# Local attention: the softmax row sums move from the scalar engine's accumulator to a vector reduction

**Trace summary.** How to read it: one execution, slowest core, us unless ns; L and a number is a source line. 1 busy time by engine, 2 the same in 40 slices (tenths; PEclk the granted TensorE clock), 3 DMA queues, 4 the chain that set the end, 5 groups by cost and what they waited for, 6 DMA issues and landing times. The chain is left out here.

```text
span 1321.3 us, 29306 instructions
## 1 busy us (share of the span) xinstructions
PE 1181.3 (89%) x10690; PEld 683.2 (52%) x10690; DVE 973.7 (74%) x1945; ACT 908.6 (69%) x2461; POOL 657.9 (50%) x860
## 2 busy tenths in 40 slices
PE   3999988999986488898999999986799989899988
PEld 2677754677753253333333333331477766577755
DVE  7888745778756968689899999852677755677845
ACT  2888834788831466785878778885588863688852
POOL 4887638777613246311011331133777736777821
PEclk9999989999987767898999999997899999899989
DMA  7111100111100000000000100000011100011101
GB/s 238 26 34 33 34 1 5 33 33 27 32 1 4 1 2 2 2 2 2 1 2 1 65 2 2 2 2 1 15 32 33 34 17 1 21 33 34 26 18 32
DMA packets 22036, 29.34 MB, mean 22 GB/s; under 512 B 5117, under 2 KB 13159, under 8 KB 21639
## 3 DMA queue, kind: packets, MB, share of 16 engines
q1 hardware_dynamic: 21831, 27.35, 8.3%
q0 software_dynamic: 64, 0.13, 0.1%
HBM read 9.97 MB, written 1.05 MB: 8 GB/s over the span
## 5 line engine op out<-in xcount | busy, mean ns | idle before, releaser
L1338 DVE TENSOR_REDUCE arena<-banks 128x1 f32<-128x512 f32 (+3 forms) x640 | 343.8, 602 | 52.6 <-PE banks L1746 28.6
L990 ACT ACTIVATE arena<-banks 128x512 f32<-128x512 f32 (+3 forms) x640 | 294.3, 544 | 76.7 <-PE banks L1774 76.0
L801 ACT ACTIVATE arena<-banks,arena 128x128 f32<-128x128 f32 x512 | 228.5, 475 | 0.5
L596 POOL TENSOR_TENSOR arena<-arena,nhalf 128x16 f32<-128x16 f32 x64 | 187.4, 2928 | 5.3
L1746 PE MATMUL banks<-arena 64*128 64x512 bf16 (+3 forms) x640 | 175.8, 373 | 11.3 <-DVE arena L1338 4.2
L1774 PE MATMUL banks<-arena 64*128 64x512 bf16 (+3 forms) x640 | 170.0, 365 | 16.1 <-DMA arena<-arena 8.5
L733 POOL TENSOR_SCALAR_AFFINE_SELECT arena<-arena 128x128 f32<-128x128 f32 x256 | 70.3, 292 | 210.7 <-ACT arena L990 206.6
L1790 PE MATMUL banks<-arena 128*16 128x512 f32 (+3 forms) x1280 | 152.8, 550 | 1.9 <-POOL arena L733 1.5
L1774 PEld LDWEIGHTS banks<-arena 64*128 64x128 bf16 x640 | 47.0, 94 | 154.6 <-ACT arena L990 120.6
L1104 DVE TENSOR_REDUCE arena<-banks 128x8 f32<-128x1024 f32 x64 | 78.4, 1226 | 57.5 <-PE banks L1394 57.5
L1052 DVE TENSOR_TENSOR arena<-banks,arena 128x512 f32<-128x512 f32 x128 | 88.1, 689 | 34.6 <-ACT arena L791 17.1
(11 more groups left out here) (177 smaller groups left out, 2424.9 us busy)
## 6 DMA issues: line engine op xcount, KB each, us to landing
arena<-arena SPq DMA_DIRECT2D x124, 128.0 KB, 2.4
arena<-c_rot SPq DMA_DIRECT2D x1, 2048.0 KB, 8.8
wqkv<-L_ffn_wqkv SPq DMA_DIRECT2D x2, 768.0 KB, 6.3
arena<-c_rot SPq DMA_DIRECT2D x1, 1536.0 KB, 8.8
xm<-L_attn_x SPq DMA_DIRECT2D x2, 512.0 KB, 4.9
arena<-arena SPq DMA_DIRECT2D x64, 3.0 KB
out<-xm SPq DMA_DIRECT2D x4, 256.0 KB, 2.3
w<-L_ffn_w SPq DMA_DIRECT2D x2, 341.0 KB
```

Of the source, the lines that this page charges most:

```text
L596: nc.gpsimd.tensor_tensor(rn[:, (n + 1) % 4], ss[:, (n + 1) % 4], nhalf[:, 0:16], ALU.pow).then_inc(s_qk_rnorm, 1)
L801: last = sc.activation(prob[:, r, p, :], psum[5 + r][:, p * P:(p + 1) * P], ACT.Exp, bias=nm[:, n % 2, r, p:p + 1], scale=rn[:, n % 4, 2 * ...
L990: sc.activation(pb[:, n % 8, 0:w], psum[psB[n % 3]][:, 0:w], ACT.Exp).then_inc(s_b_exp, 1)
L1338: ve.tensor_reduce(mpart[:, 4 * CH[ch][0] + h, k, c:c + 1], psum[ring_bank[ev, n]][:, 0:w], AX.X, ALU.max).then_inc(s_a_max, 1)
```

**Old kernel.**

| | before |
|---|---|
| median of 3 runs | 1323.98 us (1320.93 to 1325.39) |
| profiled execution, its own time | 1323.03 us |
| its span | 1321.3 us |
| TensorE (PE) busy | 1181.3 us, 89% |
| VectorE (DVE) busy | 973.7 us, 74% |
| ScalarE (ACT) busy | 908.6 us, 69% |
| GpSimd (POOL) busy | 657.9 us, 50% |
| L801 exponentials | x512, 228.5 us |
| L801 accumulator reads | x512, 113.5 us |

**Computes.**

```python
q = l2norm(q) * qs
k = l2norm(k) * ksc
q, k = rotary_xpos(q, k)
...
sim = jnp.einsum('bhwid,bhwjd->bhwij', bq, bk)
...
sim = jnp.where(mask, -jnp.finfo(sim.dtype).max, sim)
attn = jax.nn.softmax(sim, axis=-1)
out = jnp.einsum('bhwij,bhwjd->bhwid', attn, bv)
```

**Modification.** The exponentials no longer write a sum. VectorE reduces all eight squares of `prob` in one instruction at the head of the next step, ahead of the reciprocal; ScalarE waits for that before it writes `prob` again.

```diff
+        s_p_sum = sem("p_sum")
...
                     last = sc.activation(prob[:, r, p, :], psum[5 + r][:, p * P:(p + 1) * P], ACT.Exp, bias=nm[:, n % 2, r, p:p + 1],
-                                         scale=rn[:, n % 4, 2 * p + r:2 * p + r + 1], accum_out=sm[:, n % 2, r, p:p + 1])
+                                         scale=rn[:, n % 4, 2 * p + r:2 * p + r + 1])
...
                 if 0 <= n < T:
                     act.wait_ge(s_score_max, K + 1)
+                    if K > 0:
+                        act.wait_ge(s_p_sum, K)
                     exps(n, 0).then_inc(s_exp0, 1)
...
                 if 0 <= n - 1 < T:
                     dve.wait_ge(s_exp1, K)
+                    ve.tensor_reduce(sm[:, (n - 1) % 2].rearrange("p r c -> p (r c)"), prob[:].rearrange("p r c k -> p (r c) k"), AX.X, ALU.add).then_inc(s_p_sum, 1)
+                    dve.wait_ge(s_p_sum, K)
                     ve.reciprocal(rs[:, (n - 1) % 2], sm[:, (n - 1) % 2]).then_inc(s_p_recip, 1)
```

**Forecast.** The prediction took TensorE to bound the steady tiles, with gains only where it waits for exponentials. From 1324 us it took 10 us gained and added 1.5 us lost in the first layer: 1315.5 us, range 1306 to 1325 us.

**Outcome.** Faster: a run takes 0.52% less time than it did.

The changed kernel takes 1316.57 us (median of 7 runs, 1313.65 to 1319.1); the kernel before takes 1323.98 us beside it (7 runs). The ratio is 0.9948, 95% interval 0.9931 to 0.9965: 0.5% faster, about 7 us. The profiled execution took 1316.29 us, its span is 1314.6 us.

The account below looks back on a forecast made before the run.

Parts of the forecast that it names:

- Steady tiles are bound by TensorE and keep their period: Steady tiles: TensorE busy for all of a 40 us stretch at full clock, so the period should stay.
- The sum costs 1.2 us on VectorE and fits into its idle time: VectorE, each tile: 1.21 us for 1024 columns and about 0.1 us more, within 1.7 us idle per 8.6 us period.
- The row maxima start 0.4 us later, and the shorter exponentials give that back: VectorE's row maxima, behind the sum: some 0.4 us later, recovered by shorter exponentials before the first transpose.
- An exponential with its read costs 0.43 us, without it 0.26 us: ScalarE's exponentials: 0.17 us saved for each, 0.7 us for half a tile, 1.4 us for a tile.
- The first tile gives 1.4 us, the second 0.4 us, the last 0.7 us or more: Each layer's tiles where transposes wait for exponentials: some 2.5 us for each of four layers, 10 us gained.
- The first layer loses 1 to 2 us, because its tables fill VectorE's list: First layer: the sum delays the first half's row maxima by 1.3 us; VectorE's list becomes about as long as the period.
- The sum: 1324 - 10 + 1.5: Whole kernel: 1324 us less 10 us gained plus 1.5 us lost in the first layer, about 1315.5 us.
- The strongest way to a slower kernel, the delay reaching TensorE in every tile: All 64 tiles: row maxima's 0.4 us delay reaches TensorE, ending at 1339 us; slower by over 0.3% had chance 0.14.

**Why the prediction was right, and which term was mis-sized.**

Main cause: without the accumulator reads the exponentials of a tile take 0.73 us less, and TensorE waits for exponentials only in the first two tiles and the last tile of each of the four layers (14.5 us in all before, 7.3 us after). At full clock the first tile became 0.73 us shorter (8.57 to 7.84), the second 0.62 us (8.35 to 7.73), the way from the last tile to the feed-forward part 0.72 us (7.83 to 7.11). These three together are 2.07 us for a later layer; in the first layer the second tile became 0.26 us longer and tiles 2 to 14 0.18 us longer. This makes 3 x 2.07 + (0.73 - 0.26 - 0.18 + 0.72) = 7.2 us, if the fourth layer, whose start no trace shows at full clock, gains like the second; measured were 7.4 us between the medians. The change made in those 12 of 64 tiles alone took 1316.87 us against 1316.57 us for the full change and 1323.79 us before; made in the other 52 tiles alone it took 1325.88 us.

- *Steady tiles are bound by TensorE and keep their period.* Right: 8.59 to 8.60 us on both sides; TensorE is busy for 40.00 of 40 us. The Trainium skill, page "Perfetto Trace Analysis", section "Optimization Strategies", says to optimise the engines that block when the matmul engine is idle waiting for them. The traces agree: 32 us less work on ScalarE in the steady tiles gained nothing, and the 7 us came from 12 tiles where TensorE waited.
- *The sum costs 1.2 us on VectorE and fits into its idle time.* Right: 1.21 us for 1024 columns. The Trainium skill, page "VectorE: DVE Perf Modes", section "The perf-mode tier table", has such reductions at the basic rate only, whatever the type; the trace agrees as far as it goes, 1.21 us for this sum and 1.21 us for the sum of squares over as many columns. That it fits holds only together with the shorter exponentials: with the sum added and the reads kept, tiles 3, 7 and 11 of each later layer took 8.87 us and the kernel 1329.29 us.
- *The row maxima start 0.4 us later, and the shorter exponentials give that back.* Right: in steady tiles they start 0.29 us later, and 0.62 us later where VectorE had its second copy of k to make; even there the first transposes of the probabilities begin 6.20 us into the tile, as before.
- *An exponential with its read costs 0.43 us, without it 0.26 us.* This is the term that was mis-sized. The price without a read was taken from a copy of 128 columns; the exponential without its read takes 0.35 us from start to start. So half a tile saves 0.36 us, not 0.7 us, and a tile 0.73 us, not 1.4 us. No run isolates why a copy costs less than an exponential.
- *The first tile gives 1.4 us, the second 0.4 us, the last 0.7 us or more.* Measured: 0.73, 0.62 and 0.72 us. The first was too large by the mis-sized term. The second was too small: 0.4 us is about the wait that TensorE's row showed (0.39 us), but what both halves save adds up in ScalarE's list, and the second half's transposes began 0.55 us sooner (6.62 us into the tile in place of 7.17) and the next tile 0.62 us sooner. The last agrees with half a tile at the doubled price; it was a whole tile at the true one, so its number is right by luck. Together 8.3 us in place of the forecast 10 us.
- *The first layer loses 1 to 2 us, because its tables fill VectorE's list.* The size was right: 1.1 us, 0.91 of them in tile 1, where the sum delayed the row maxima from 1.49 us behind the start of the scores to 2.58 us. The reading behind it was too wide. It rested on one tile whose row maxima had no idle time before them; in the trace before, only tiles 3 and 7 are so, right behind the second copy of k, and tiles 1, 2, 4, 5, 6 and 8 had 0.3 to 0.8 us of idle time there. The row maxima came 0.8 to 1.2 us later in these eight tiles, not 1.3 us, yet tiles 2 to 14 lost only 0.18 us together; with the sum added and the reads kept they lost 2.5 us, so it is the shorter exponentials that made up for it.
- *The sum: 1324 - 10 + 1.5.* The forecast 1315.5 us came within 1.1 us of the measured 1316.57 us, and that is in part luck: in each later layer the first tile was put 0.7 us too high and the second 0.2 us too low, and the loss was 1.1 us in place of 1.5 us.
- *The strongest way to a slower kernel, the delay reaching TensorE in every tile.* It didn't happen: with the sum alone added, it reached TensorE in the first layer and in every fourth tile of the others, 5.4 us by the tile periods and 5.5 us measured.

**What to carry to other kernels.**

Count the waits of the bounding engine, not the work taken from another: 512 accumulator reads had 113.5 us in the profile, and only the 96 of them in the first two tiles and the last of each layer brought a gain when they went. Price an instruction by its start-to-start distance in a row of its own kind: the length of an overlapped row (0.22 us for a read that cost 0.09 us) and a neighbour of another kind (a copy for an exponential) both gave twice the saving. Work moved to an engine that is idle on average must also fit in the step where that engine's list is longest; here the shorter exponentials paid for that step.

**What was not expected of the hardware.**

The row of an exponential hardly changes when it no longer accumulates (475 ns mean in both), although the engine is free 0.09 us earlier; the read had overlapped with the last part of the exponential. The Trainium skill, page "ScalarE: Activation LUTs", section "What ACT_TABLE_LOAD costs", has 186 ns and 0.833 ns for each column, about 93 ns more for each operand read through a pointer, and an overlap of about 93 ns between neighbours. An estimate from it, for 128 columns with bias and scale as such operands, is 0.48 us for a row and 0.39 us from start to start. The row agrees (475 ns); the measured distance of 0.35 us is shorter, and the measurement decides.

Stretches at half clock (granted 0.50) came at the starts of the later layers, behind steps in which TensorE had been idle, but not at the same place in each trace. They cost up to 3.1 us for the first two tiles of the second layer: 21.44 us with the sum added and the reads kept, against 18.34 us at full clock with the change only in tiles 2 to 14. Idle time did not always bring one: in that last kernel TensorE was busy for 1.70 of 5 us at the start of this layer and the granted clock stayed at 1.00, while before it was busy for 1.83 of 5 us and the clock fell to 0.50. The Trainium skill, page "TensorE: Matmul & The Clock Gate", section "Part 1: The HAM clock gate (the "warmup" mystery)", says that the moment of such a change varies from run to run. One trace of each kernel cannot show this; the runs of one kernel spread by up to 9 us (1310.65 to 1319.98 us with the change in tiles 0, 1 and 15 alone). A difference of 2 us in one layer between two single traces is therefore not yet an effect of a change.
